# A GRU, attention and FFN block on one core: the gate table kept in fp32 and split on GpSimd, four tokens at a time

## The chip, the cores and the metric

The kernel runs on one core of a Trainium2 chip. The metric is device time in microseconds (us), median of three runs. The core's engines work side by side and wait for each other through semaphores: TensorE (PE, matmuls), VectorE (DVE), ScalarE (ACT), GpSimd (POOL) and SyncE (SP, which issues the DMAs).

## What is computed

The reference takes x (4 sequences of 256 tokens, 256 wide) and a condition vector for each sequence. A GRU runs over the 256 tokens and starts from the condition:

```python
def cell(h, x):
    gi = x @ W_ih + b_ih
    gh = h @ W_hh + b_hh
    i_r, i_z, i_n = jnp.split(gi, 3, axis=-1)
    h_r, h_z, h_n = jnp.split(gh, 3, axis=-1)
    r = jax.nn.sigmoid(i_r + h_r)
    z = jax.nn.sigmoid(i_z + h_z)
    n = jnp.tanh(i_n + r * h_n)
    h_new = (1.0 - z) * n + z * h
    return (h_new, h_new)
...
x = x + _L0_attn_ref(_L0_cond_ref(cond, x, W_ih, W_hh, b_ih, b_hh), Wq, Wk, Wv, Wo, ...)
x = x + _L0_ffn_ref(_L0_cond2_ref(x, 1, ...), router_w, wg, wu, wd)
```

The states go through a causal differential attention (16 heads, with rotary embedding), then come a pooled conditioning with a layer norm, and a mixture of 8 experts with quantised weights.

## The kernel before

The GRU is a chain of 256 steps, and its input part, gi, needs no chain. The kernel computes gi for all tokens as a gate table, `gtab`, and adds it in each step by a small matmul into PSUM. To keep fp32 accuracy with 16-bit matmuls, every fp32 number is split into parts: the gate table into three bf16 parts (high, middle, low, side by side as the last index of `gtab`), W_hh into two fp16 parts (`whp`), Wq, Wk and Wv into three bf16 parts (`wqp`). W_hh and the state are scaled by powers of two that come from their largest absolute values.

**Set-up (everything ahead of the first step).** SP issues the loads in one queue: W_hh whole, the condition broadcast to all partitions, the biases, all constants `cf` (with the identity that transposes need), x in four pieces, W_ih, Wq, Wk, Wv, then the late ones. DVE takes the largest absolute value of W_hh in each partition (L786) and of the condition (L789); GpSimd joins the first over partitions by `partition_all_reduce` (L440); DVE makes the scales (L797 to L805) and the biases, scales and splits W_hh (L814 to L817), casts some constants (L820 to L824), splits the bias row `btab`, and prepares the first state (L836 to L841). PE transposes x (L1203) and ACT copies it to SBUF (L575). The gate table is 12 pieces of 128 rows x 512 columns (128 tokens of 4 sequences): 6 row groups, for each of the two halves of the tokens. For one piece `input_gates` (L1207) issues matmuls into a bank, ACT writes bank plus bias as the high part into `gtab` (L581), DVE forms the remainder in fp32 (`remainder`, L847), ACT casts it as the middle part (L585), DVE subtracts that and writes the low part (`third`, L852). Six pieces, the first 128 tokens, are made before the first step.

**Iterations.** U = 8 steps make an iteration of a software pipeline. Iteration 0 runs the GRU alone, iterations 1 to 16 run it beside attention over at most 128 keys (L = 128), 17 to 31 beside attention over up to 256 keys (L = 256), and two more without GRU drain attention. Each engine's stream is written out by hand: `schedule` calls its `iteration`, and for step s the calls stand in a fixed order. In iteration 0 the other six pieces of the gate table are made: PE has `input_gates(6 + s)` after its step, ACT has `split(6 + s)`, DVE `remainder(6 + s)` and `third(5 + s)`; steps 6 and 7 also have PE's transposes of Wk2, Wo2 and the router (`late_transposes`) and DVE's copies of them. GpSimd splits Wq, Wk and Wv (`split_projections`), k = 0 during set-up and k = 1 as iteration 0 begins.

**One step.** PE adds W_hh h to the three gate banks (`step`: R at L1311, or L1293 when the parts are packed side by side, then Z at L1293 and N at L1321), ACT and DVE do the gates and the new state, and DVE writes it as two fp16 parts: the first by a scan (L885 hp), which releases `hi_new`, the second at L916, which releases `h_rdy`. PE's three *_in functions start a bank of the next step with its gates: `reset_in`, `update_in`, `candidate_in`. Other instructions that the prediction names are ACT's tanh for the reset gate (`d0n`, L607), DVE's rescaling of the update gate (L904) and its multiplication for attention (`join`, L962).

**The gates of eight steps.** PE reads gates from a small buffer `gblk` for the 8 steps of an iteration. GpSimd fills its halves (four steps each) from `gtab` by one copy each (`refill`, L461), at its stages 1 and 5, and releases `ga_rdy` or `gb_rdy`. GpSimd's stage s starts when step s - 1 has released `h_rdy`; it first does attention's work (`queries`, L509, among others). PE waits for `ga_rdy` and `gb_rdy` in `reset_in` of steps 0 and 4 of an iteration. In iterations with L < 256 `reset_in` of step s + 1 stands right behind the matmuls of step s; with L = 256 it stands behind that stage's attention work.

Of the kernel before, what the change touches and what calls it, by code (L numbers as in the profile page):

```python
# [72 lines left out]
def adaln_attn_ffn(nc, x, cond, W_ih, W_hh, b_ih, b_hh, Wq, Wk, Wv, Wo, lq1, lk1, lq2, lk2, ln_w, ln_b,  # L73
                   rms_w, Wk2, Wo2, gamma, beta, router, wg, wu, wd, consts, out):
    with ExitStack() as ctx:
# [49 lines left out]
        bc = sb("bc", [P, 2, 6])  # L125
# [4 lines left out]
        condb = view(ar_cond, 0, [B * D])  # L130
# [6 lines left out]
        grem = view(ar_in, 0, [4, 512])  # L137
        gtab = view(ar_gates, 0, [T + U, 3, 8, 3], BF16)
# [96 lines left out]
        MH, PH, SH, MW, MWA, PW, SW, SS, INV, NSH, RINV, SWH, HINV = (sc[:, i:i + 1] for i in range(13))  # L235


        ld = {n: sem("ld_" + n) for n in ("const", "x", "whh", "wih", "cond", "bias", "qkv", "late")}
# [7 lines left out]
        mw_all = sem("mw_all")  # L246
        gi_mm, gi_rd = sem("gi_mm"), sem("gi_rd")
        g_r1, g_p2, g_p3 = sem("g_r1"), sem("g_p2"), sem("g_p3")
        wqp_rdy = sem("wqp_rdy")
# [39 lines left out]
        def _(sp):  # L289
            rows = lambda w: w.rearrange("(c p) n -> p c n", p=P)  # L290
            sp.dma_start(whh[:], rows(W_hh)).then_inc(ld["whh"], 16)
            sp.dma_start(condb[:], cond.rearrange("b d -> (b d)").partition_broadcast(P)).then_inc(ld["cond"], 16)
# [4 lines left out]
            sp.dma_start(cf[:], consts).then_inc(ld["const"], 16)  # L297
            for b in range(B):
                sp.dma_start(xtb[b:P:B, :, :], x[b].rearrange("(j t) h -> t j h", t=32)).then_inc(ld["x"], 16)
            sp.dma_start(wih[:], rows(W_ih)).then_inc(ld["wih"], 16)  # L300
            for i, w in enumerate((Wq, Wk, Wv)):
                sp.dma_start(wqkv[:, :, i * D:(i + 1) * D], rows(w)).then_inc(ld["qkv"], 16)
# [97 lines left out]

        def g_at(c):

            m, hf = c % 6, c // 6
            return gtab[:, hf * P:(hf + 1) * P, m // 2, (m % 2) * B:(m % 2) * B + B, :]

        tb4 = lambda ap: ap.rearrange("p (t b) -> p t b", b=B)


        @block.gpsimd
        def _(pool):  # L410
# [13 lines left out]
            g.memset(eps[:], 1e-8).then_inc(init, 1)  # L424
            g.memset(zeros[:], 0.0).then_inc(init, 1)
# [4 lines left out]
            g.memset(ones1[:], 1.0).then_inc(init, 1)  # L430
# [4 lines left out]
            pool.wait_ge(init, 14)  # L435
# [3 lines left out]
            pool.wait_ge(scales, 1)  # L439
            g.partition_all_reduce(MWA, MW, P, RMAX).then_inc(mw_all, 1)  # L440

            pool.wait_ge(scales, 4)
            pool.wait_ge(ld["qkv"], 48)
            def split_projections(k):
                link(g.tensor_scalar(wqkv[:, k], wqkv[:, k], HINV, None, ALU.mult))
                link(g.tensor_copy(wqp[:, k, 0], wqkv[:, k]))
                link(g.tensor_tensor(wqkv[:, k], wqkv[:, k], wqp[:, k, 0], ALU.subtract))
                link(g.tensor_copy(wqp[:, k, 1], wqkv[:, k]))
                g.tensor_tensor(wqp[:, k, 2], wqkv[:, k], wqp[:, k, 1], ALU.subtract).then_inc(wqp_rdy, 1)

            split_projections(0)

            pool.wait_ge(g_p3, 6)
            g.tensor_copy(gblk[:, 0:4], gtab[:, 0:4]).then_inc(ga_rdy, U)
            g.tensor_copy(gblk[:, 4:8], gtab[:, 4:8]).then_inc(gb_rdy, U)
            split_projections(1)
# [61 lines left out]
            def iteration(i, recurrence, L, Lp, w, wt):  # L518
                v = counter(i)
                if isinstance(i, int) and i == 1:  # L520
                    pool.wait_ge(g_p3, 12)
                for s in range(U):
# [18 lines left out]
                    if s == 5 and recurrence:  # L541
                        refill(i, v, 0, U, ga_used, ga_rdy)
# [1065 lines left out]
```

## Time and profile before

| what | us |
|---|---|
| median of three runs | 821.17 (818.32 to 823.49) |
| the profiled execution, its own time | 824.03 |
| its span, first to last instruction | 822.2 |
| PE busy in the span | 735.4 (89%) |
| DVE busy | 679.0 (83%) |
| ACT busy | 496.0 (60%) |
| POOL busy | 275.3 (33%) |

Times in the rows are us from the start of the span unless marked ns. A busy PE includes matmuls that wait in the pipeline. The granted clock is the share of full speed that TensorE's clock was given. Spans on POOL are rough.

### The profile page before, as it was taken

What the parts mean: (1) busy time and instruction counts of PE and PEld (TensorE: products, weight loads), DVE (VectorE), ACT (ScalarE), POOL (GpSimd) and SP (SyncE); (2) the same over time, 40 slices, a digit from 0 to 9 for tenths busy, and PEclk for the clock granted to TensorE, in tenths of its full rate; (3) what the DMA queues carried; (4) which work ended last, traced back from release to release, by engine and by line L of the source; (5) the groups of instructions that cost most, each with busy time, mean ns of one, the idle gap of its engine ahead of it and who ended that gap; (6) DMA issues with size and microseconds to landing.
All of it is one profiled execution on the core that took longest, in us unless ns stands there. A gap on an engine that the chain in (4) does not pass through costs nothing.

```text
span 822.2 us, 38321 instructions
## 1 busy us (share of the span) xinstructions
PE 735.4 (89%) x12974; PEld 649.6 (79%) x12974; DVE 679.0 (83%) x3700; ACT 496.0 (60%) x1912; POOL 275.3 (33%) x659
## 2 busy tenths in 40 slices
PE   4357999999999999999999999999999997828985
PEld 2134899999999999999999999999989985615443
DVE  3855788888888888889899999999989977557695
ACT  2455377777777777776777777777655555125311
POOL 3330333434333343343333333333333330022430
PEclk9786599999999999999999999999999998655899
DMA  7100000000000000000000000000000000000000
GB/s 260 29 1 2 3 17 15 13 13 13 24 15 13 13 13 13 13 24 5 16 15 13 13 13 13 13 13 2 3 2 0 0 1 1 1 0 1 1 20 32
DMA packets 13201, 13.74 MB, mean 17 GB/s; under 512 B 2300, under 2 KB 12376, under 8 KB 13144
## 3 DMA queue, kind: packets, MB, share of 16 engines
q1 hardware_dynamic: 13144, 13.01, 5.0%
q8 instruction: 32, 0.52, 0.3%
q14 instruction: 25, 0.20, 0.1%
HBM read 11.96 MB, written 1.05 MB: 16 GB/s over the span
## 4 chain that ended last, share of the span: by engine, by line
PE 72%; DVE 15%; ACT 6%; issue 4%; DMA 1%; SPq 1%; POOL 0%; DVEq 0%; ACTq 0%; POOLq 0%
PE bank_A L1362 9%; PE bank_M L1349 6%; PE bank_R L1311 6%; PE bank_S L1349 6%; PE bank_Z L1293 5%; PE bank_O L1374 5%; PE bank_N L1321 5%; PE bank_P L1335 4%; PE bank_A L1365 3%; PE bank_R L1293 3%; PE bank_R L1260 2%; PE bank_O L1373 2%; DVE ar_x L1044 2%; ACT ar_gates L585 2%; ACT ar_gates L581 1%
## 5 line engine op out<-in xcount | busy, mean ns | idle before, releaser
L509 POOL TENSOR_TENSOR qb<-qT,cf 128x128 f32<-128x128 f32 x256 | 121.0, 474 | 169.9 <-DVE hp L916 165.2
L1362 PE MATMUL bank_A<-Cm,pr 128*128 128x64 f32 x768 | 128.1, 276 | 0.3 <-ACT As L625 0.3
L625 ACT COPY As<-bank_A 128x192 f32<-128x192 f32 (+1 forms) x256 | 88.3, 345 | 55.5 <-PE bank_A L1365 51.2
L1362 PEld LDWEIGHTS bank_A<-Cm,pr 128*128 128x128 f32 x768 | 106.1, 192 | 17.5 <-DVE Cm L962 0.8
L1293 PE MATMUL bank_Z<-hp,whp 128*128 128x32 f16 x2048 | 93.1, 184 | 0.0
L1374 PE MATMUL bank_O<-As 128*128 128x64 f32 x512 | 92.3, 262 | 0.0
L1321 PE MATMUL bank_N<-hp,whp 128*128 128x16 f16 x2048 | 89.4, 173 | 0.0
L1311 PE MATMUL bank_R<-hp,whp 128*128 128x32 f16 x2192 | 81.4, 182 | 1.7 <-DVE hp L885 1.6
L609 ACT ACTIVATE tz<-zsum 128x8 f32<-128x8 f32 x256 | 54.3, 212 | 41.9 <-DVE zsum L885 41.9
L1374 PEld LDWEIGHTS bank_O<-As 128*128 128x128 f32 x512 | 78.4, 193 | 0.3 <-issue 0.2
L611 ACT ACTIVATE d1h<-nsum 128x8 f32<-128x8 f32 x256 | 55.7, 218 | 31.9 <-DVE nsum L885 29.2
L1349 PE MATMUL bank_S<-ar_k,qb 128*128 128x128 f32 (+1 forms) x256 | 72.6, 366 | 0.4
L1349 PE MATMUL bank_M<-ar_k,qb 128*128 128x128 f32 (+1 forms) x256 | 72.7, 366 | 0.0
L1365 PE MATMUL bank_A<-cf,ar_v 128*128 128x128 f32 x256 | 71.6, 280 | 0.0
L1311 PEld LDWEIGHTS bank_R<-hp,whp 128*128 128x128 f16 x2192 | 68.6, 96 | 3.0 <-DVE hp L885 2.1
L1293 PEld LDWEIGHTS bank_Z<-hp,whp 128*128 128x128 f16 x2048 | 70.6, 96 | 0.0
L975 DVE TENSOR_REDUCE AT<-om 128x8 f32<-128x64 f32 x256 | 68.9, 269 | 1.4
L1321 PEld LDWEIGHTS bank_N<-hp,whp 128*128 128x128 f16 x2048 | 69.8, 96 | 0.0
L885 DVE TENSOR_TENSOR_SCAN nsum<-d0n,bank_N 128x48 f32<-128x48 f32 x256 | 64.0, 250 | 5.8
L916 DVE TENSOR_TENSOR hp<-h,hp 128x8 f16<-128x8 f32 x256 | 44.6, 174 | 28.6 <-DVE h L885 2.3
L962 DVE TENSOR_TENSOR Cm<-selL,rl 128x64 f32<-128x64 f32 x256 | 67.1, 262 | 0.1
L885 DVE TENSOR_TENSOR_SCAN zsum<-d0z,bank_Z 128x24 f32<-128x24 f32 x256 | 51.7, 202 | 16.3 <-PE bank_Z L1293 12.4
(348 smaller groups left out, 2167.6 us busy)
## 6 DMA issues: line engine op xcount, KB each, us to landing
ar_att<-in_L_ffn_wg SPq DMA_DIRECT2D x8, 256.0 KB, 2.7
ar_att<-in_L_ffn_wu SPq DMA_DIRECT2D x8, 256.0 KB, 2.6
ar_att<-in_L_ffn_wd SPq DMA_DIRECT2D x8, 256.0 KB, 2.7
xtb<-in_x SPq DMA_DIRECT2D x4, 256.0 KB, 5.3
out<-ar_v SPq DMA_DIRECT2D x32, 32.0 KB, 1.8
ar_whh<-in_L_cond_W_hh SPq DMA_DIRECT2D x1, 768.0 KB, 4.8
ar_wih<-in_L_cond_W_ih SPq DMA_DIRECT2D x1, 768.0 KB, 7.0
cf<-in_consts SPq DMA_DIRECT2D x1, 571.0 KB, 5.5
```

The costliest lines, as they stand in the source:

```text
L509: g.tensor_tensor(qb[:, n % 4], qT[:, h, :, b].unsqueeze(1).broadcast_to([P, SM, U]), C["qmask"].unsqueeze(2).broadcast_to([P, SM, U]), AL ...
L625: a.copy(As[:, p, 0:w], bA[:, 0:w]).then_inc(at_cp, 1)
L885: scan = lambda o, d0, d1: nc.vector.tensor_tensor_scan(flat(o), flat(d0), d1, 0.0, ALU.mult, ALU.add)
L962: TT(Cm[:, p], selL[:], rl[:, p:p + 1].broadcast_to([P, 64]), ALU.mult).then_inc(c_rdy, 1)
L975: nc.vector.tensor_reduce(AT[:, h].rearrange("p (q b) -> p q b", b=B)[:, :, b], om[:, n % 2].rearrange("p h q -> p q h"), AX_X, ALU.add).t ...
L1293: last = mm(to[:, :, :, 0:2], w(g, m, k, wp), h[:, k, :, 1:3].unsqueeze(1).broadcast_to([P, wide // 8, B, 2]), start=False, stop=(k == KC ...
L1311: last = mm(copies(bR, wide // B)[:, :, o:o + B], w(0, m, k, wp), h[:, k, :, part].unsqueeze(1).broadcast_to([P, wide // B, B]), start=Fal ...
L1321: last = mm(bN[:, o:o + 24].rearrange("p (b d c) -> p b d c", d=2, c=3)[:, :, :, 0:2], w(2, m, k, wp), h[:, k, :, 1:3].unsqueeze(2).broadc ...
L1349: mm(bank[:, 0:L], qb[:, n % 4].rearrange("p h q -> p (h q)"), kT[:, h, b, 0:L], start=True, stop=False, skip_group_check=True)
L1362: mm(bA[:, c * 64:(c + 1) * 64], pr[:, n % 2, c * P:(c + 1) * P], Cm[:, n % 2], start=True, stop=True)
L1365: nc.tensor.transpose(bA[:, o:o + P], vT[:, h, b, L - P:L], ident).then_inc(at_mm, 1)
L1374: mm(bO[:, 0:64], As[:, n % 2, w:w + P], As[:, n % 2, w - 64:w], start=(L == P), stop=True).then_inc(o_mm, 1)
```

## The change

Set-up: W_hh is loaded in two halves with a semaphore each; the identity is loaded on its own, the remaining constants after x; the first 32 tokens of each sequence (`x0`) are loaded ahead of W_ih, the other tokens behind it. The maxima no longer use GpSimd: DVE reduces both halves of W_hh and the transposed condition to columns, PE turns the three columns into rows (behind the transposes of `x0`), DVE reduces the rows, PE spreads the two results to all partitions by a matmul with ones, and DVE makes the scales from that. ACT makes the high part of one half of W_hh with the scale applied, DVE the rest in fused instructions. GpSimd prepares the first state and the bias table; the casts of constants move to GpSimd's stages 0 to 4 of iteration 0.

Gate table: `gtab` is fp32, written by ACT alone (bank plus bias). Its 18 pieces are 6 row groups for tokens 0 to 31 (before the first step), for tokens 32 to 127 (iteration 0, steps 0 to 5) and for tokens 128 to 255 (iteration 1, steps 0 to 5). PE's transposes of x follow in the same order. GpSimd now makes the three bf16 parts of four tokens by four instructions (high, rest, middle, low) straight into `gblk`: for the second half at its stages 0, 1 and 2, for the first half at stages 5, 6 and 7. Each waits for the one before by a semaphore. The wait for `ga_rdy` and `gb_rdy` is a function of its own, `block_in`; for L < 256 it keeps its place, for L = 256 it moves ahead of `update_in`.

Projections: ACT (high, middle) and DVE (remainder, low) split Wq, Wk and Wv in six slices during iteration 0, where GpSimd did it. The transposes of Wk2, Wo2 and the router, and DVE's copies, move to the first iteration without GRU.

```diff
-            pool.wait_ge(scales, 1)
-            g.partition_all_reduce(MWA, MW, P, RMAX).then_inc(mw_all, 1)
...
-            def refill(i, v, h, k, used, rdy):
-                pool.wait_ge(used, v(k))
-                g.tensor_copy(gblk[:, 4 * h:4 * h + 4], gtab[:, bass.ds(i * U + (U + 4 * h), 4)]).then_inc(rdy, U)
+            def high(h, src, n):
+                g.tensor_copy(blk(h)[:, :, :, :, 0], src).then_inc(g_high[h], U)
+                pool.wait_ge(g_high[h], n)
+            def rest(h, src, n):
+                g.tensor_tensor(grem[:, h], src, blk(h)[:, :, :, :, 0], ALU.subtract).then_inc(g_rest[h], U)
+                pool.wait_ge(g_rest[h], n)
+            def middle(h, n):
+                g.tensor_copy(blk(h)[:, :, :, :, 1], grem[:, h]).then_inc(g_mid[h], U)
+                pool.wait_ge(g_mid[h], n)
+            def low(h, rdy):
+                g.tensor_tensor(blk(h)[:, :, :, :, 2], grem[:, h], blk(h)[:, :, :, :, 1], ALU.subtract).then_inc(rdy, U)
...
-                    if s == 1 and recurrence and not (isinstance(i, int) and i == 0):
-                        refill(i - 1, v, 1, 0, gb_used, gb_rdy)
-                    if s == 5 and recurrence:
-                        refill(i, v, 0, U, ga_used, ga_rdy)
+                    if recurrence and not (isinstance(i, int) and i == 0):
+                        if s == 0:
+                            pool.wait_ge(gb_used, v(0))
+                            high(1, refill(i - 1, 1), v(U))
+                        if s == 1:
+                            rest(1, refill(i - 1, 1), v(U))
+                            middle(1, v(U))
+                        if s == 2:
+                            low(1, gb_rdy)
+                    if recurrence:
+                        if s == 5:
+                            pool.wait_ge(ga_used, v(U))
+                            high(0, refill(i, 0), v(2 * U))
+                            rest(0, refill(i, 0), v(2 * U))
+                        if s == 6:
+                            middle(0, v(2 * U))
+                        if s == 7:
+                            low(0, ga_rdy)
...
+            def place_gates(c):
+                act.wait_ge(gi_mm, c + 1)
+                a.activation(g_at(c), tb4(g_bank(c)), ACT.Identity, bias=biasc[:, c % 6:c % 6 + 1]).then_inc(gi_rd, 1)
...
+            def first_iteration(s):
+                if s < 6:
+                    place_gates(6 + s)
+                else:
+                    act.wait_ge(xt_mm, s - 2)
+                    a.copy(xT[:, s - 6, 4 * P:], (bM, bS)[s - 6][:]).then_inc(xt_cp, 1)
+                if s < 6:
...
+                    a.activation(wq_slice(s, 0), wqkv_slice(s), ACT.Identity, scale=HINV).then_inc(wq_hi, 1)
+                if 1 <= s < 7:
+                    act.wait_ge(wq_rem, s)
+                    a.copy(wq_slice(s - 1, 1), wqkv_slice(s - 1)).then_inc(wq_mid, 1)
...
                     if isinstance(i, int) and i == 0:
+                        if s == 0:
+                            pe.wait_ge(xt_cp, 3)
                         if s < 6:
                             input_gates(6 + s)
+                        else:
...
+                            turn_rest(s - 6)
+                    if isinstance(i, int) and i == 1:
+                        if s == 0:
+                            pe.wait_ge(wqp_rdy, 6)
+                            pe.wait_ge(casts, 5)
+                        if s < 6:
+                            input_gates(12 + s)
```

## Rows read from the trace of the kernel before

**Rows 1.** Stretches of the span: set-up, iteration 0, iteration 1, rest with 128 keys, 256 keys.
```profile
0.00:46.15 46.15, 16.98 (x49) 8.87 (x50) 29.55 (x56) 17.75 (x17) 14.41 (x29) 0.85 0.39 129
46.15:86.13 39.98, 29.17 (x400) 19.37 (x397) 23.54 (x86) 19.05 (x40) 7.96 (x8) 0.76 0.01 1
86.13:101.48 15.35, 14.55 (x305) 13.39 (x306) 10.39 (x62) 5.70 (x29) 5.15 (x14) 0.53 0.02 4
101.48:373.50 272.02, 269.68 (x6242) 260.81 (x6241) 241.79 (x1574) 200.15 (x890) 108.17 (x288) 1.00 0.05 15
373.50:665.10 291.60, 289.58 (x5346) 269.89 (x5345) 265.49 (x1645) 204.23 (x820) 105.28 (x283) 1.00 0.03 8
```

**Rows 2.** The chain of work that ended last, end of the set-up: start, us, what.
```profile
42.95 2.41 DVE ar_gates L852 x2
45.49 0.43 POOL gblk L454
```

**Rows 3.** The timeline of the set-up: start, us, engine, line, what, idle before.
```profile
5.52 1.75 DVE L786 TENSOR_REDUCE sc<-ar_whh 128x1 f32<-128x1536 f32 x1 [5.52 <-DMA ar_whh<-in_L_cond_W_hh]
...
11.46 1.11 PE L1203 MATMUL bank_S<-cf,xtb 128*128 128x128 f32 x4 [2.44 <-DMA xtb<-in_x]
...
16.19 0.38 POOL L440 PARTITION_ALL_REDUCE sc<-sc  x1 [9.78 <-DMA wqkv<-in_L_attn_Wv]
...
16.68 0.15 DVE L797 TENSOR_SCALAR sc<-sc 128x1 f32<-128x1 f32 x1 [7.14 <-POOL sc L440]
...
23.50 2.60 POOL L445 TENSOR_SCALAR wqkv<-wqkv,sc 128x768 f32<-128x768 f32 x1 [6.93 <-issue]
```

**Rows 4.** Groups of instructions by form in the set-up: busy us, mean ns, idle before.
```profile
L847 DVE SCALAR_TENSOR_TENSOR ar_in<-bank_S,biasc,ar_gates 128x512 f32<-128x512 f32 x2 | 1.5, 747 | 0.0
...
L448 POOL CAST wqp<-wqkv 128x768 bf16<-128x768 f32 x1 | 0.9, 860 | 0.1
...
L575 ACT COPY ar_x<-bank_S 128x512 f32<-128x512 f32 x1 | 0.6, 585 | 10.6 <-PE bank_S L1203 10.6
```

**Rows 5.** Groups of instructions of the whole span.
```profile
L642 ACT ACTIVATE ar_att<-ar_att,wlim,wsi 128x256 f32<-128x256 f32 x48 | 28.8, 601 | 2.7 <-DVE wsi L986 2.7
...
L461 POOL COPY gblk<-ar_gates 128x288 bf16 (+1 forms) x63 | 27.0, 428 | 17.8 <-DVE hp L916 17.8
```

**Rows 6.** The timeline of one step of iteration 0: PE's gates, ACT behind them.
```profile
56.52 1.96 PE L1212 MATMUL bank_S<-ar_x,ar_wih 128*128 128x512 f32 x4
...
58.52 1.39 ACT L581 ACTIVATE ar_gates<-bank_S,biasc 128x512 bf16<-128x512 f32 x1 [0.47 <-PE bank_S L1212]
...
59.65 1.39 ACT L585 CAST ar_gates<-ar_in 128x512 bf16<-128x512 f32 x1
...
60.80 0.26 ACT L607 ACTIVATE d0n<-bank_R 128x8 f32<-128x8 f32 x1
```

**Rows 7.** The timeline of step 7 of iteration 7: GpSimd's stage 7, PE's next `reset_in`.
```profile
207.38 0.46 POOL L509 TENSOR_TENSOR qb<-qT,cf 128x128 f32<-128x128 f32 x1 [1.27 <-DVE hp L916]
...
208.03 0.22 PE L1260 MATMUL bank_R<-gblk,SI 128*128 128x8 bf16 x3
```

**Rows 8.** The timeline: DVE instructions that start inside one of GpSimd, three places.
```profile
52.05 1.64 POOL L449 TENSOR_TENSOR wqp<-wqkv,wqp 128x768 bf16<-128x768 f32 x1
...
52.90 0.83 DVE L904 TENSOR_SCALAR d0h<-tz 128x8 f32<-128x8 f32 x1
...
207.50 0.42 DVE L962 TENSOR_TENSOR Cm<-selL,rl 128x64 f32<-128x64 f32 x1
...
209.65 0.37 POOL L467 COPY hist<-hp 128x128 f16<-128x128 f16 x1 [0.47 <-DVE hp L916]
209.65 0.21 DVE L962 TENSOR_TENSOR Cm<-selL,rl 128x64 f32<-128x64 f32 x1
```

**Rows 9.** The timeline with 256 keys: the state's second part, then PE's next step.
```profile
504.81 0.17 DVE L916 TENSOR_TENSOR hp<-h,hp 128x8 f16<-128x8 f32 x1
...
505.04 0.37 PE L1293 MATMUL bank_R<-hp,whp 128*128 128x32 f16 x8
```

More of the change, by code:

```diff
@@ L290, in _ @@
             rows = lambda w: w.rearrange("(c p) n -> p c n", p=P)
[L291 to L292 removed]
+            for k in range(KC):
+                sp.dma_start(whh[:, k], W_hh[k * P:(k + 1) * P, :]).then_inc(ld[f"whh{k}"], 16)
+            sp.dma_start(C["ident"], consts[:, 0:P]).then_inc(ld["ident"], 16)
             for k in range(KC):
@@ new lines, in low, with first_casts @@
+            def low(h, rdy):
+                g.tensor_tensor(blk(h)[:, :, :, :, 2], grem[:, h], blk(h)[:, :, :, :, 1], ALU.subtract).then_inc(rdy, U)
+            pool.wait_ge(gi_rd, 6)
+            for h, rdy in ((0, ga_rdy), (1, gb_rdy)):
+                src = gtab[:, 4 * h:4 * h + 4]
+                high(h, src, U)
+                rest(h, src, U)
+                middle(h, U)
+                low(h, rdy)
+            def first_casts(s):
+                if s == 0:
+                    pool.wait_ge(ld["const"], 16)
+                    g.tensor_copy(identb[:], C["ident"]).then_inc(casts, 1)
+                if s == 1:
+                    g.tensor_copy(maskb[:], C["causal"]).then_inc(casts, 1)
+                if s == 2:
+                    g.tensor_copy(trib[:], C["tri"]).then_inc(casts, 1)
+                if s in (3, 4):
+                    e = slice(4 * (s - 3), 4 * (s - 3) + 4)
+                    g.tensor_copy(eselb[:, e], C["ident"][0:E, e].unsqueeze(2).broadcast_to([E, 4, P])).then_inc(casts, 1)
@@ L1207, in input_gates, with turn_x @@
-            def input_gates(c):
-                m, hf = c % 6, c // 6
-                if c >= 4:
-                    pe.wait_ge(g_r1, c - 3)
+            def turn_x(out, tile, k):
+                return nc.tensor.transpose(out, xtb[:, tile, k * P:(k + 1) * P], ident)
+            pe.wait_ge(ld["x0"], 16 * B)
+            for k in range(KC):
+                last = turn_x(bS[:, k * P:(k + 1) * P], 0, k)
+            last.then_inc(xt_mm, 1)
+            pe.wait_ge(col_max, 3)
+            for i, col in enumerate((MW0, MW1, MH)):
+                last = nc.tensor.transpose(bN[0:1, i * P:(i + 1) * P], col, ident)
@@ L1238, in _, with turn_rest @@
-            pe.wait_ge(whp_rdy, KC + 7)
-            pe.wait_ge(init, 16)
+            pe.wait_ge(ld["x"], 16 * B)
+            pe.wait_ge(gi_rd, 4)
+            for k in range(KC):
+                for tile in range(1, 4):
+                    last = turn_x((bP, bS)[k][:, (tile - 1) * P:tile * P], tile, k)
+                last.then_inc(xt_mm, 1)
+            def turn_rest(k):
+                for tile in range(4, NT):
+                    last = turn_x((bM, bS)[k][:, (tile - 4) * P:(tile - 3) * P], tile, k)
+                last.then_inc(xt_mm, 1)
```

334 lines of the change are left out of this document (177 added, 157 removed).

## The prediction

> **What bounds the kernel now.** I read the table of stretches first. In both long stretches PE is busy 269.68 of 272.02 us and 289.58 of 291.60 us at full clock, so they are bound by PE; the three stretches in front are not: the set-up takes 46.15 us with PE busy 16.98, iteration 0 takes 39.98 us, iteration 1 15.35 us [rows 1]. Next the chain that ended last: the set-up ends with DVE's low parts (L852), then GpSimd's copy to `gblk` [rows 2], so the reader is to see that the first step waits for a table of 128 tokens although it needs eight. The timeline says why that work starts late: DVE waits 7.14 us for the maximum that GpSimd joins over partitions at 16.19, though W_hh was there at 5.52; x is there only at 11.46 [rows 3]. In iteration 0 one piece of gates is a loop over three engines: gates 1.96 us on PE, high part 1.39 and middle part 1.39 on ACT, and only behind them the tanh that frees PE's next `reset_in` [rows 6]. Last the rows where GpSimd meets DVE and PE [rows 7 to 9], because the change gives GpSimd work in every iteration.
>
> **Set-up.** The new chain has these links. (a) Loads: x0 is small and lies behind W_hh and a few short loads; W_hh landed at 5.52 us whole [rows 3], some six issues more put x0 at about 7.8. W_ih is issued at about 6.2 and, taking as long as W_hh did from the start, lands at about 11.0. (b) Maxima: transposes of x0 and of three columns, two row reductions, the matmul with ones and five small DVE instructions, the small ones 0.15 us each [rows 3] plus a wait: scales at about 11.0. (c) From there side by side: ACT's high part of half of W_hh, 768 columns against 0.60 us for 256 with a scale [rows 5], 1.6 us, to 12.7; PE's six pieces of 128 columns, a quarter of 1.96 us each [rows 6], from 11.0 to 14.0; DVE's two scalings and four fused instructions (0.75 us for 512 columns [rows 4]), 3.2 us, to 14.4; GpSimd's ten small instructions at some 0.35 with their waits, to 14.6. ACT then writes six pieces of gates and is done at about 14.7. (d) GpSimd's four instructions for four tokens, 96 columns each. A subtraction of 128 columns took 0.46, of 768 1.64 [rows 7, 8], which makes 0.40 for 96; a cast took 0.86 for 768 [rows 4] and cannot cost less than the 0.2 that is left of the copy's 0.43 for 288 [rows 5], say 0.27. With three waits 1.6 us: gates ready at 16.3, the first step at about 17. Gain 46.15 - 17 = **29 us**. Bounds: 15.5 if every link overlaps better, 24 if GpSimd's first instruction stands still again as L445 did for 6.93 us [rows 3]; gain 22 to 30.6.
>
> Those gaps before and behind the only custom instruction (9.78 and 6.93 us [rows 3]) are most of the hole, and the change takes it out. The Trainium skill (GPSIMD Engine Reference, Instruction dispatch) says that the first call of freshly loaded code pays a load of about 6 us with no instruction to show for it; the 6.93 us agrees. By that rule alone an ordinary instruction has nothing to load in the new set-up, and the 24 above falls away.
>
> **Iteration 0.** Six steps still carry gates, but 384 columns instead of 512, and ACT's queue changes. Loop before: 1.96 + 1.39 + 1.39 less overlap + tanh 0.26 and the reset, some 4.7 us between gates. Loop after: gates 384/512 of 1.96 = 1.47; ACT's write of 384 columns in fp32 between 0.45 (the contiguous 512 took 0.585 [rows 4]) and 1.05 (as slow as the strided 1.39 [rows 6]), I take 0.6, as fp32 runs of four are nearer to contiguous; the high part of a slice 0.6 [rows 5]; the middle part 0.4; tanh 0.26; reset and waits 0.4: 3.7 us at full clock. PE's clock was 0.76 here [rows 1]; at the lower of its two levels the gates cost 1.4 more. I take 3.9. First step 2.6 (nothing queued on ACT), five loops 19.5, the two steps with transposes of x 3.0 and 2.4: 27.5 us against 39.98, gain **12.5**. DVE's two new instructions in a step (about 0.4 each) hide beside ACT. Bounds: gain 5 (all at the lower level, slow write) to 15.
>
> **Iteration 1.** It now carries the other half: in six steps 512 columns, 1.96 us. ACT's write hides only in part, since the next tanh stands behind it: about 3.4 us a step against 15.35/8 = 1.9, and 0.5 more where the projections are too. That is 6 x 1.5 + 1 = +10 at full clock; the stretch ran at 0.53 [rows 1], and all at that level adds 6 x 1.96 more, +22. Entering from a busier iteration 0 I take **+12**.
>
> **The 29 iterations behind.** Before, two copies of 0.43 [rows 5] in GpSimd's 18 us; after, eight instructions, 2.7 us with waits. GpSimd has room, so three places count. First, stage 7 with 128 keys: GpSimd starts at 207.38 with `queries`, which ends at 207.84, and PE comes to the `reset_in` of the next step at 208.03 [rows 7]. `low` now lies between: 207.80 + 0.40 + a semaphore = 208.25, so PE, the bounding engine, loses 0.2 us. Queued behind that wait are score, turn and mix of the stage. 15 iterations, +3 us; bounds 0 to 6 (a subtraction of 0.3 or 0.6). Second, port sharing with DVE: L904, eight columns, took 0.83 until a GpSimd subtraction had ended, and L962 0.42 instead of 0.21 beside `queries` [rows 8]. Of the eight instructions four are subtractions. With 256 keys the state's second part is ready at 504.98 and PE starts at 505.04 [rows 9]: 0.06 us, which a semaphore takes, so no slack. That is stage 6; stages 4 to 7 are alike, and 0 to 3 start up to half a us later. There `low` at stage 7 and `rest` at stage 5 cost up to 0.2 each where they meet L962, 0.25 an iteration, 15 iterations: +4. Third, stages 0 to 2 hide the rest behind the projections. Sum **+7**, bounds 0 to 20. With 256 keys `block_in` stands behind the attention work, over 1 us later, and waits for nothing.
>
> What a GpSimd copy or cast does to DVE decides the upper bound. Row: at 209.65 a GpSimd copy and L962 start together, and L962 takes its normal 0.21 [rows 8]; so I charge nothing for casts. The Trainium skill (SBUF — State Buffer, Who interferes with whom) says that a DVE instruction with two SBUF inputs is blocked for the whole of a GpSimd instruction that reads SBUF. The copy and L962 are such a pair, and the trace does not agree with it; by the rule all eight instructions would count, the rival D below.
>
> **Tail.** Ten fp32 transposes, at most 0.28 us each (four in 1.11 [rows 3]), come into a stretch where PE is busy: 0 to 2.8, and half of that, **+1.5**; in iteration 0 they stood beside ACT.
>
> **Sum.** -29 - 12.5 + 12 + 7 + 1.5 = -21 us. Against the profiled execution, 824.03, that is 803; the median of the runs is 2.9 lower, 821.17, and what is timed is a median, so I forecast **800 us**. The sum of the ends: 782 to 830.
>
> **Rivals.** B, the set-up's gain is given back in iterations 0 and 1: PE stays at its lower level, iteration 0 gains 6, iteration 1 costs 22, the rest and the tail 8.5: -29 - 6 + 22 + 8.5 = -4.5, 817 us. For it: 0.76 and 0.53 in these stretches; against: those ran with PE idle a quarter of the time, and PE is now denser. C, GpSimd's new work is hidden wholly and PE runs at full clock: -29 - 15 + 9 + 1 = -34, 787 us. For it: GpSimd is 33% busy; against: 207.84 to 208.03 leaves no room for an instruction. E, the 6.93 us gap comes again before GpSimd's first arithmetic: 807 us. D, slower: each of the eight instructions holds up DVE's state chain, as L904's 0.83 and L962's 0.42 show. At 0.25 us each that is 8 x 0.25 x 31 = 62 us, less the other terms' 28: 855 us. It decides from 0.9 us an iteration, 28/31. Against it: four of the eight are copies with a cast, the early stages have slack, and the copy of [rows 8] held up nothing.
>
> **How the numbers follow.** Forecast 0.50, C 0.18, B 0.14, E 0.10, D 0.08. This kernel's measurement can tell about 1% from no change, 8 us. Faster by more than that are the forecast, C and E, 0.78; B is within it, 0.14; D is slower, 0.08. The range leaves out D and the tails of C and B: 786 to 818.
>
> **What would show it.** Right: the first step's R matmul at 16 to 19 us; no hole on GpSimd before it; iteration 0 in 26 to 31 us, iteration 1 in 25 to 31 with six steps of 3 us or more; in iterations 2 to 16 PE waiting 0.1 to 0.4 us for GpSimd at the `reset_in` behind step 7, and the 18.1 us of an iteration (272.02/15) become 18.3 to 18.5; with 256 keys 19.4 (291.60/15) become 19.7 or so. Wrong: a first step behind 22 us (loads or GpSimd), iteration 1 over 35 us (clock), or iterations longer by 0.9 us (D).

## The result and the profile after

The changed kernel takes 788.98 us (median of four runs, 788.42 to 790.56) against 821.78 (818.32 to 823.49): a ratio of 0.961, 95% interval 0.957 to 0.964. That is 32.8 us, where the forecast had 21. The profiled execution took 788.9 us with a span of 787.1, so 35.1 us less span than before.

The page of the changed kernel: the span, busy time by engine, and the clock granted to TensorE in 40 slices.

```profile
span 787.1 us, 38709 instructions
...
PE 723.5 (92%) x13003; PEld 643.7 (82%) x13003; DVE 652.9 (83%) x3669; ACT 481.1 (61%) x1921; POOL 327.0 (42%) x860
...
PEclk9999999999999999999999999999999998755999
```

POOL has 52 us more to do and the span is shorter: it is not the bound. The slices of the clock are full until the drain.

The stretches of the changed kernel: set-up, iteration 0, iteration 1, iterations 2 to 16 (128 keys), 17 to 30 (256 keys). Columns: length, busy time of PE, PEld, DVE, ACT and POOL with their counts, granted clock, DMA share, GB/s.

```profile
0.00:18.05 18.05, 8.40 (x46) 7.03 (x47) 7.43 (x25) 5.57 (x12) 10.79 (x38) 1.00 0.76 258
18.05:40.99 22.94, 18.75 (x342) 13.88 (x340) 13.60 (x72) 12.31 (x45) 4.66 (x13) 1.00 0.15 36
40.99:64.60 23.61, 23.04 (x384) 16.28 (x385) 12.27 (x76) 9.95 (x40) 7.29 (x21) 1.00 0.01 2
64.60:338.12 273.52, 267.25 (x6180) 257.71 (x6179) 242.16 (x1561) 197.40 (x883) 134.88 (x375) 1.00 0.05 15
338.12:612.74 274.62, 273.23 (x5055) 255.01 (x5053) 250.55 (x1549) 195.26 (x779) 126.16 (x350) 1.00 0.03 9
```

Before these are held against [rows 1], one bound of mine must be put right. I ended iteration 0 of the kernel before at 86.13 us; that is the R matmul of step 9, not of step 8. Ended at the right step, the two iterations of the kernel before read:

```profile
46.15:82.69 36.54, 26.50 (x344) 16.94 (x341) 20.50 (x72) 18.51 (x37) 7.67 (x7) 0.78 0.01 2
82.69:101.48 18.79, 17.22 (x361) 15.81 (x362) 13.43 (x76) 6.24 (x32) 5.45 (x15) 0.52 0.01 3
```

(So an iteration 1 of eight steps took 18.79 us and not 15.35, and it ran nearly all at the lower of the clock's two levels, 1.2 GHz, which the profile shows as 0.50.) The end of the 128 keys was set one step late too: iterations 2 to 16 took 269.67 us and 17 to 30 took 274.32. With that, the terms of the sum:

| stretch | predicted | measured |
|---|---|---|
| set-up, to the first step's R matmul | -29 | -28.1 (46.15 to 18.05) |
| iteration 0 | -12.5 | -13.6 (36.54 to 22.94) |
| iteration 1 | +12 | +4.8 (18.79 to 23.61) |
| iterations 2 to 16 | +3 | +3.9 |
| iteration 17 to the last step's R matmul | +4 | +0.1 |
| behind it: the ten transposes; the x1 matmuls; the rest | +1.5 | +0.9; -3.3; +0.2 |
| sum | -21 | -35.1 |

The set-up of the changed kernel, where [rows 3] showed the holes (timeline: start, us, engine, line, what, idle before):

```profile
3.83 1.89 DVE L882 TENSOR_REDUCE sc<-ar_whh 128x1 f32<-128x768 f32 x2 [3.83 <-DMA ar_whh<-in_L_cond_W_hh]
...
7.59 0.69 PE L1276 MATMUL bank_S<-cf,xtb 128*128 128x128 f32 x2 [1.79 <-DMA xtb<-in_x]
...
10.43 1.23 PE L1296 MATMUL bank_A<-ar_x,ar_wih 128*128 128x128 f32 x4
...
11.73 0.60 POOL L470 TENSOR_SCALAR h<-bc,sc 128x8 f32<-128x8 f32 x1 [5.57 <-DVE sc L904]
...
15.97 0.34 POOL L488 CAST gblk<-ar_gates 128x96 bf16<-128x96 f32 x1 [0.30 <-ACT ar_gates L667]
...
17.44 0.39 POOL L503 TENSOR_TENSOR gblk<-grem,gblk 128x96 bf16<-128x96 f32 x1
...
17.89 0.23 PE L1359 MATMUL bank_R<-gblk,SI 128*128 128x8 bf16 x3 [1.32 <-POOL gblk L503]
```

GpSimd's first arithmetic waits for DVE's scales and for nothing else: no stretch of idle time without a releaser stands ahead of it.

One step of iteration 0, the loop of [rows 6]:

```profile
24.83 1.54 PE L1296 MATMUL bank_O<-ar_x,ar_wih 128*128 128x384 f32 x4
...
26.41 0.58 ACT L667 ACTIVATE ar_gates<-bank_O,biasc 128x384 f32<-128x384 f32 x1 [0.73 <-PE bank_O L1296]
...
26.88 0.50 ACT L686 ACTIVATE wqp<-wqkv,sc 128x256 bf16<-128x256 f32 x1
...
27.28 0.39 ACT L689 CAST wqp<-wqkv 128x256 bf16<-128x256 f32 x1
...
27.58 0.18 ACT L708 ACTIVATE d0n<-bank_R 128x8 f32<-128x8 f32 x1
...
27.90 0.22 PE L1359 MATMUL bank_R<-gblk,SI 128*128 128x8 bf16 x3 [0.67 <-ACT d0n L708]
```

From one reset to the next (24.74 to 27.90) it takes 3.16 us, 3.1 in the mean of the loops, where the prediction took 3.9. The reader is to see that each instruction of ACT starts 0.1 us before the row above it ends.

Step 7 of iteration 8, with 128 keys, where [rows 7] had `queries` and PE's reset alone:

```profile
190.00 0.47 POOL L576 TENSOR_TENSOR qb<-qT,cf 128x128 f32<-128x128 f32 x1 [1.03 <-DVE hp L994]
...
190.43 0.40 POOL L503 TENSOR_TENSOR gblk<-grem,gblk 128x96 bf16<-128x96 f32 x1
190.47 0.19 DVE L963 TENSOR_TENSOR_SCAN zsum<-d0z,bank_Z 128x24 f32<-128x24 f32 x1
...
190.88 0.23 PE L1359 MATMUL bank_R<-gblk,SI 128*128 128x8 bf16 x3 [0.28 <-POOL gblk L503]
```

PE stands still for 0.28 us for `low`. Step 7 of iterations 3 to 15 takes 2.37 us in the mean, before 2.11; the other seven steps differ by 0.05 or less.

### The profile page after: what moved, and what is told of

The parts are those of the page before. It is cut to its first block, busy times and chain, and to the rows that moved or that the text cites. A ratio compares the mean times of both kernels' runs of the same rounds, so it can differ in the third digit from the quotient of the medians.

```text
span 787.1 us, 38709 instructions
## 1 busy us (share of the span) xinstructions
PE 723.5 (92%) x13003; PEld 643.7 (82%) x13003; DVE 652.9 (83%) x3669; ACT 481.1 (61%) x1921; POOL 327.0 (42%) x860
## 4 chain that ended last, share of the span: by engine, by line
PE 72%; DVE 15%; issue 5%; ACT 4%; POOL 2%; SPq 1%; DMA 1%; DVEq 0%; POOLq 0%; ACTq 0%
PE bank_A L1461 9%; PE bank_M L1448 6%; PE bank_R L1410 5%; PE bank_S L1448 5%; PE bank_O L1473 5%; PE bank_Z L1392 5%; PE bank_N L1420 5%; PE bank_P L1434 4%; PE bank_R L1392 3%; PE bank_A L1464 3%; PE bank_O L1472 2%; PE bank_R L1359 2%; DVE ar_x L1117 2%; DVE nsum L963 2%; PE bank_A L1494 1%
## 5 line engine op out<-in xcount | busy, mean ns | idle before, releaser
L1461 PEld LDWEIGHTS bank_A<-Cm,pr 128*128 128x128 f32 x768 | 105.9, 192 | 17.6 <-DVE Cm L1040 1.0
L1410 PE MATMUL bank_R<-hp,whp 128*128 128x32 f16 x2192 | 79.7, 182 | 1.1 <-DVE hp L963 1.1
L1040 DVE TENSOR_TENSOR Cm<-selL,rl 128x64 f32<-128x64 f32 x256 | 73.4, 287 | 0.0
L994 DVE TENSOR_TENSOR hp<-h,hp 128x8 f16<-128x8 f32 x256 | 44.8, 175 | 27.5 <-DVE h L963 0.3
```

The lines of the kernel that those rows point to most:

```text
L1040: TT(Cm[:, p], selL[:], rl[:, p:p + 1].broadcast_to([P, 64]), ALU.mult).then_inc(c_rdy, 1)
L1410: last = mm(copies(bR, wide // B)[:, :, o:o + B], w(0, m, k, wp), h[:, k, :, part].unsqueeze(1).broadcast_to([P, wide // B, B]), start=Fal ...
L1461: mm(bA[:, c * 64:(c + 1) * 64], pr[:, n % 2, c * P:(c + 1) * P], Cm[:, n % 2], start=True, stop=True)
```

## The experiments

Every kernel starts from the changed one. Medians stand beside its 788.98 us, ratios beside its 0.961; step and iteration lengths are taken from R matmul to R matmul in one trace each. In the nine traces whose set-up is that of the changed kernel the first R comes between 17.66 and 19.54 us, so a single trace tells the set-up's length to a us or so.

**The join of the maximum.** The column maxima of W_hh are joined by GpSimd again:

```diff
+            pool.wait_ge(col_max, 3)
+            g.partition_all_reduce(MWA, MW, P, RMAX).then_inc(state_0, 1)
...
-            for i, col in enumerate((MW0, MW1, MH)):
+            for i, col in enumerate((MWA, MWA, MH)):
```

> The maximum of W_hh is joined over the partitions by GpSimd's all-reduce again, everything else as in the changed kernel. Theory 1 (the set-up's gain is the two gaps around the one custom instruction, 9.78 us before it and 6.93 us behind it): the all-reduce ends at about 16.6 us, the next arithmetic of GpSimd starts at about 23.5 instead of 11.73, and the first step's R matmul comes at 29 to 31 us instead of 18.05; with iterations 0 and 1 as they are, 800 to 803 us. Theory 2 (the gain comes from the loads that are issued in another order and from the table of 32 tokens alone; the join costs its 0.38 us): first R at 18 to 19 us, 789 to 790 us. Theory 3, on top of 1: PE has been idle for some 10 us more ahead of the first step, so iteration 0 starts at the lower clock and takes 2 to 5 us more than its 22.94.

804.98 us (802.28 to 806.01), ratio 0.978 (0.974 to 0.981). The first R comes at 30.41 us. GpSimd's timeline:

```profile
13.62 0.38 POOL L468 PARTITION_ALL_REDUCE sc<-sc  x1 [7.45 <-issue]
26.01 0.32 POOL L472 TENSOR_SCALAR h<-bc,sc 128x8 f32<-128x8 f32 x1 [12.01 <-issue]
```

An instruction of 0.38 us has idle time of 7.45 and 12.01 us around it that the profile puts down to no releaser (the second in part to the scales, ready at 17.6; the 8.4 us behind them have none). The first R stands where theory 1 put it. Theory 3 is seen in the stretches (ahead of the first step, and behind it):

```profile
26.00:30.20 4.20, 1.01 (x2) 0.14 (x2) 0.00 (x0) 0.00 (x0) 3.40 (x15) 0.50 0.44 124
30.41:35.00 4.59, 4.59 (x72) 3.19 (x70) 1.23 (x7) 1.16 (x5) 1.79 (x6) 0.50 0.01 4
35.00:40.00 5.00, 4.32 (x61) 3.04 (x59) 2.73 (x13) 2.53 (x10) 0.20 (x1) 0.87 0.00 0
```

PE was idle for 5.5 us ahead of 28.5, the clock stood at the lower level, and the first steps ran at it: iteration 0 took 24.74 us instead of 22.94 (a little under what was expected), and iteration 1, entered at the lower level again, 25.52 instead of 23.61.

**The second pieces ahead of the first step.** The six pieces of 96 tokens move from iteration 0 into the set-up:

```diff
+            pe.wait_ge(xt_cp, 3)
+            for c in range(6, 12):
+                input_gates(c)
...
-                        if s < 6:
-                            input_gates(6 + s)
-                        else:
+                        if s >= 6:
```

> The six pieces of 96 tokens stand ahead of the first step instead of in iteration 0 (table of 128 tokens made before the first step, as in the kernel before). Theory 1 (within a step the gates lie mostly beside the recurrence's own chain, so moving them out of the set-up is a gain of its own): first R at 26 to 27.5 us instead of 18.05, iteration 0 takes 18 to 20 us instead of 22.94, total +4 to +6, 793 to 795 us. Theory 2 (PE pays for the gates wherever they stand): first R at 26 to 27.5, iteration 0 at 14 to 15, total 788 to 790 us.

790.89 us (789.33 to 791.58), ratio 0.961 (0.958 to 0.964): 1.9 us more, with runs that overlap, so no difference that can be told. First R at 25.83 (+7.8), iteration 0 18.05 (-4.9), net +2.9 in the trace; iteration 0 is as theory 1 had it, but the two theories expected +4 to +6 and -1 to +1 in all, and neither was met. Iteration 0 as a stretch:

```profile
25.83:43.88 18.05, 14.44 (x320) 12.37 (x315) 14.22 (x72) 9.92 (x40) 4.41 (x8) 0.62 0.11 31
```

Without the gates PE has gaps and the clock falls to 0.62 in the mean; so what the moved matmuls free is not their full time.

**Both of these together.** The two edits above in one kernel.

> Both parts of the set-up undone: GpSimd's all-reduce joins the maximum of W_hh, and the six pieces of 96 tokens stand ahead of the first step. Theory 1 (the two run beside each other: GpSimd stands still from 14.0 to 26.0 us behind the all-reduce in any case, and PE and ACT make the six pieces meanwhile): first R at 30 to 31.5 us, as with the join alone. Theory 2 (the two prices add): 38 to 38.5 us. What is then left to the 46.15 us of the kernel before is the price of a table in three parts made by ACT and DVE, and of the order of the loads: 15 us by theory 1, 8 us by theory 2.

798.01 us (two runs of this one), ratio 0.970 (0.967 to 0.973), 7 us faster than with the join alone. First R at 32.65: of the 7.8 us of the second pieces all but 2.2 hide behind the gap on GpSimd, closer to theory 1. So in the changed kernel the join costs 12.4 us by itself, 6.8 on top of the pieces, and both together 14.6. Of the 46.15 us of the kernel before 13.5 belong to what neither edit puts back: the table in three parts made by ACT and DVE in the set-up, DVE's share of the small set-up work, GpSimd's splitting of the projections beside it, and the order of the loads. These weren't taken apart. Nor is 12.4 us the join's share of the 28.1, as the kernel before has another path; the account below says why.

**The wait in stage 7, first try.** `low` moves one stage ahead:

```diff
                         if s == 6:
                             middle(0, v(2 * U))
-                        if s == 7:
                             low(0, ga_rdy)
```

> The third part of the first four tokens (low) is made in stage 6 instead of stage 7. Theory 1 (iterations 3 to 15 are longer by 0.26 us each because PE waits at the reset behind step 7 for this one instruction): step 7 of iterations 3 to 15 falls from 2.368 us back to about 2.11, total -3.5 to -4, 785 to 785.5 us. Theory 2 (GpSimd is late as a whole in that half, and stage 6 with the values has no room): the wait moves to the values or the queries, step 7 stays above 2.3 us, 788 to 790 us.

790.24 us (788.29 to 791.12), ratio 0.959 (0.957 to 0.962). Step 7 falls to 2.28 us only; that is below theory 2's 2.3, and theory 1's 2.11 is missed by far. PE's wait is gone; the timeline shows what came in its place:

```profile
189.41 0.40 POOL L503 TENSOR_TENSOR gblk<-grem,gblk 128x96 bf16<-128x96 f32 x1
189.49 0.37 DVE L962 TENSOR_TENSOR_SCAN hp<-d0h,d1h 128x24 f16<-128x24 f32 x1
...
189.99 0.71 PE L1409 MATMUL bank_R<-hp,whp 128*128 128x32 f16 x16
```

The scan that makes the new state takes 0.37 us instead of 0.20: it ends 0.05 us behind the subtraction. In iterations 3 to 15 it takes 0.38 us in the mean in this stage. Iterations 2 to 16 are 1.4 us shorter in this trace, which the median does not show; the same trace is longer in places that the edit does not touch (1.7 us in the x1 stretch, see the transposes below). The port price of the prediction is real; it is paid where the subtraction lies beside an instruction of the chain.

**The wait in stage 7, second try.** `low` stays in stage 7 but goes ahead of `queries`, a place that lies neither behind them nor beside the state scan:

```diff
+                    if s == 7 and recurrence:
+                        low(0, ga_rdy)
                     if un:
                         queries(v, s, un[0])
...
-                        if s == 7:
-                            low(0, ga_rdy)
```

> The third part of the first four tokens stays in stage 7 but stands ahead of the queries in GpSimd's order, not behind them. Theory 1 (two prices lie here: the wait of PE, 0.26 us, if it comes late, and DVE's state scan, 0.17 us, if it lies beside that scan as in stage 6; at the head of stage 7 it lies beside neither, and the queries that it delays by 0.5 us are wanted only a stage later): step 7 of iterations 3 to 15 falls from 2.368 us to 2.09 to 2.13, total -3.4 to -4, 785 to 786 us. Theory 2 (the queries or DVE's join for the values come late in its place): step 7 or step 0 keeps 0.15 us or more of it, 787.5 to 790 us.

784.87 us (783.82 to 787.66), ratio 0.954 (0.952 to 0.957). Step 7 takes 2.10 us.

```profile
188.36 0.39 POOL L503 TENSOR_TENSOR gblk<-grem,gblk 128x96 bf16<-128x96 f32 x1 [0.99 <-DVE hp L994]
188.47 0.36 DVE L1040 TENSOR_TENSOR Cm<-selL,rl 128x64 f32<-128x64 f32 x1
...
188.70 0.47 POOL L576 TENSOR_TENSOR qb<-qT,cf 128x128 f32<-128x128 f32 x1
...
188.99 0.22 PE L1359 MATMUL bank_R<-gblk,SI 128*128 128x8 bf16 x3
```

PE's reset names no releaser any more. `Cm` is held up as in [rows 8], and has time for it. Theory 1 holds.

**No splitting at all.**

```diff
-                            high(0, refill(i, 0), v(2 * U))
-                            rest(0, refill(i, 0), v(2 * U))
+                            g.tensor_copy(blk(0)[:, :, :, :, 0], refill(i, 0)).then_inc(ga_rdy, U)
...
-                        if s == 6:
-                            middle(0, v(2 * U))
-                        if s == 7:
-                            low(0, ga_rdy)
```

> Left out: in the loop GpSimd makes only the high part of each four tokens, one instruction as in the kernel before; the other two parts keep the values of the first tokens. Theory 1 (the splitting costs the wait at stage 7 and next to nothing else): -3.7 to -4.5, 784.5 to 785.5 us, iterations 17 to 30 unchanged within 0.05 us each. Theory 2 (the splitting also costs DVE at the shared port): iterations 17 to 30 are 0.2 us or more shorter each, 780 to 782 us.

785.44 us (785.26 to 786.08), ratio 0.955 (0.952 to 0.957). Iterations 17 to 30 take 19.68 us in the mean against 19.62, so not shorter: theory 2 falls. Against theory 1's 0.05 they are 0.07 longer, in steps 3 and 4. That is not the splitting: in stage 3 DVE's `join` (L1040) takes 0.34 us here instead of 0.21, as it starts inside a GpSimd instruction of attention (`qT`), and so it does in the traces with the join of the maximum and without the third pieces (0.34 and 0.33), whose edits do not touch this loop. Why some traces fall this way is open. Taking six of eight instructions away gains no more than moving one of them did.

**Four more subtractions an iteration.**

```diff
+                    if recurrence and not (isinstance(i, int) and i == 0) and s % 2 == 1:
+                        g.tensor_tensor(gx[:], grem[:, 1], blk(1)[:, :, :, :, 1], ALU.subtract).then_inc(row_mm, 2)
+                        pool.wait_ge(row_mm, v(s - 6))
```

> Added: four more subtractions of 96 columns on GpSimd in each of the 30 iterations behind the first, at the end of its work in stages 1, 3, 5 and 7; their result goes nowhere. By the places in the trace of the changed kernel three of the four would lie beside DVE's scan, its second scan or the low part with 128 keys, and two with 256 keys. Theory 1 (a GpSimd subtraction costs DVE only what it overlaps of the state chain, some 0.1 to 0.2 us where it does): with 128 keys 0.2 to 0.6 us an iteration, with 256 keys 0.05 to 0.3, total +4 to +13, 793 to 802 us. Theory 2 (every GpSimd instruction holds up the chain, 0.25 us each): 1.0 us an iteration, +30, 819 us. Theory 3 (none does): +0 to +1, 789 to 790.5 us.

799.64 us (798.62 to 799.93), ratio 0.971 (0.968 to 0.975): 10.7 us more. Iterations 3 to 15 are 0.34 us longer, 18 to 26 0.28: theory 1. Where the price shows is telling: in stage 1 with 128 keys the state scan took 0.41 us instead of 0.20, yet step 1 stayed at 2.44 us, as PE's projections stand in it; step 3, which has none, went from 2.23 to 2.41.

**ACT's order in iteration 0.**

```diff
-                if s < 6:
-                    place_gates(6 + s)
-                else:
+                if 1 <= s < 7:
+                    place_gates(5 + s)
+                if s >= 6:
...
+                if between:
+                    between(u)
                 act.wait_ge(z_sum, v(u + 1))
```

(`between` makes the middle part of the slice before.)

> ACT's queue in iteration 0 only: the middle part of a slice stands between two tanhs of the step, and the write of a piece of gates comes one step later, behind the last tanh, with the high part behind it. Theory 1 (in iteration 0 PE's gates lie beside the recurrence and what is on the path is ACT's queue, 0.66 us from the end of the R matmuls to d0n's tanh): iteration 0 falls from 22.94 us to 19 to 20.5 us, total -2.5 to -4, 785 to 787 us. Theory 2 (PE's gates set the step and ACT hides beside them): iteration 0 stays at 22 us or more, 788 to 790 us.

783.61 us (782.96 to 785.80), ratio 0.953 (0.950 to 0.956). Iteration 0:

```profile
18.57:37.16 18.59, 17.89 (x343) 13.76 (x339) 14.47 (x72) 12.34 (x44) 5.23 (x13) 1.00 0.18 37
```

It is 4.35 us shorter, more than theory 1 gave it. Held against the 18.05 us without any gates, at 0.62 of the clock, the reader sees that the six pieces, 9.2 us of matmuls, are now almost free: they fill PE's gaps and the clock stays at the upper level. What iteration 0 would take without them at full clock was not measured.

**The third pieces left out.**

```diff
-                    if isinstance(i, int) and i == 1 and s < 6:
-                        place_gates(12 + s)
...
-                        if s < 6:
-                            input_gates(12 + s)
```

> Left out: the six pieces of gates for tokens 128 to 255, their matmuls on PE and their writes on ACT in iteration 1; the table holds zeros there, set by four memsets on GpSimd in iteration 0. Theory 1 (with these pieces PE is busy 23.04 of 23.61 us in iteration 1, so they cost what PE takes for them, less the slack that the recurrence leaves): with them left out iteration 1 takes 14.5 to 16.5 us at full clock, total -7 to -9, 780 to 782 us. Theory 2 (the pieces also keep PE at its upper clock level; without them iteration 1 falls to the lower one, as before): granted clock 0.5 to 0.6 in it, 18 to 19 us, total -4.5 to -5.5, 783.5 to 784.5 us. Theory 3, the price that the prediction set (1.5 us for each of six steps and 1 more, at full clock): 13 to 14 us, 779 us.

783.23 us (782.16 to 784.79), ratio 0.953 (0.950 to 0.957). Iteration 1:

```profile
40.58:58.32 17.74, 16.68 (x361) 15.43 (x361) 12.68 (x77) 6.37 (x34) 7.27 (x21) 0.62 0.01 3
```

It takes 17.74 us, 5.9 less, with the clock at 0.62: near theory 2, a little under its range, as the clock stood at the upper level for longer than in the kernel before (0.52). The pieces' 11.8 us of matmuls (six of 1.96) cost half of that. What iteration 1 would take without them at full clock was not measured.

**The transposes back in iteration 0.**

```diff
+                                for c in range(3):
+                                    late_transposes(c)
...
-                    if not recurrence and L and s < 3:
-                        if s == 0:
-                            pe.wait_ge(ld["late"], N_LATE)
-                        late_transposes(s)
```

> The ten transposes of the two small weights and the router stand in the last step of iteration 0 again instead of behind the last GRU step. Theory 1 (the 2 to 3 us that the changed kernel gained behind the last step are PE's clock level there, which differs from profile to profile of the same code: 155.8 to 158.7 us from the last step's R to the end so far): that stretch takes 155 to 158 us, iteration 0 is 1.5 to 3 us longer, total +1 to +2.5, 790 to 791.5 us. Theory 2 (the transposes in the drain keep the clock up, and that is the gain): the stretch takes 158.5 to 160 us with a granted clock of 0.55 to 0.65 in its first 25 us, total +3.5 to +5, 792.5 to 794 us.

790.29 us (788.89 to 791.39), ratio 0.962 (0.959 to 0.964). From the last step's R to the end 155.3 us, iterations 0 and 1 together 2.1 longer: theory 1. The stretch of the x1 matmuls (attention's output times Wo) in the kernel before:

```profile
700.17:716.54 16.37, 14.34 (x47) 11.82 (x47) 9.61 (x11) 1.62 (x2) 0.00 (x0) 0.65 0.00 0
```

The same stretch in the changed kernel:

```profile
668.14:681.18 13.04, 11.43 (x47) 9.50 (x47) 9.61 (x11) 1.63 (x2) 0.00 (x0) 0.79 0.01 1
```

In the kernel with `low` in stage 6:

```profile
668.62:683.33 14.71, 11.93 (x47) 9.99 (x47) 9.61 (x11) 1.63 (x2) 0.00 (x0) 0.78 0.00 1
```

In this kernel, without transposes ahead of it:

```profile
669.12:682.16 13.04, 10.45 (x47) 8.83 (x47) 9.61 (x11) 1.63 (x2) 0.00 (x0) 0.87 0.00 1
```

The same 47 matmuls take 13.04 us with the transposes ahead of them or without, and 14.71 in a kernel that differs from the changed one only far from there. The 3.3 us of the table go with the clock in that stretch, not with the transposes, and with the place where it falls rather than its mean (0.79 and 0.78 in the changed kernel and with `low` in stage 6). At the lower level for the first 5.4 us the stretch of the changed kernel still takes 13.04, with DVE busy all that time; with `low` in stage 6 that level comes back for 3.4 us from 678.46, and in the kernel before for 6.8 from 708.15. The other traces of changed kernels have 13.03 or 13.04 us. The transposes themselves cost 0.9 (from the last R to the first x1 matmul 37.2 us without them, 38.1 with). Whether the kernel before runs there at the lower level every time stays open, as one trace of it is all there is.

**The two good edits together.** `low` ahead of the queries, and ACT's order.

> Both edits together: the third part ahead of the queries in stage 7, and ACT's order of iteration 0. Theory 1 of each holds and they add up, since one acts in iteration 0 and the other behind iteration 2: 781 to 783 us. If only one of them holds: 785 to 787 us.

779.85 us (779.53 to 781.25), ratio 0.948 (0.945 to 0.951). The gains add up (4.1 and 5.4 us apart, 9.1 together); this version beats both kernels, by 9 us and by 42.

## Why the prediction came out as it did

**Set-up: place right, size right, cause wrong.** The first R at 18.05 stands in the predicted 16 to 19, and rival E's gap did not come: GpSimd's first arithmetic follows the scales at 11.73. The Trainium skill (GPSIMD Engine Reference, Instruction dispatch) says that the first call of freshly loaded code pays a load of about 6 us with no instruction to show for it. The trace agrees in so far as no ordinary instruction paid it here; with the join put back, 7.45 us stand ahead of the custom instruction and 8.4 between the scales and the ordinary one behind it.

The step that failed is that the two gaps around the custom instruction "are most of the hole". In the kernel before only the first lay on the path, where DVE waited 7.14 us [rows 3]. Behind the second GpSimd split the projections, was done at 31.37 and then waited 14.13 us for DVE's table:

```profile
29.73 1.64 POOL L449 TENSOR_TENSOR wqp<-wqkv,wqp 128x768 bf16<-128x768 f32 x1
29.84 1.56 DVE L837 CAST hp<-h 128x8 f16<-128x8 f32 x1
...
45.49 0.42 POOL L454 COPY gblk<-ar_gates 128x288 bf16<-128x288 bf16 x1 [14.13 <-DVE ar_gates L852]
```

So at most 7.1 of the 28.1 us are the join's. Put back, it costs 12.4 because in the changed kernel the first state and the first gates stand behind it on GpSimd. The prediction also left out what the first two rows show: the splitting held up DVE on the path of the kernel before. Four casts of eight columns (L828, L830, L832, L837) took 4.5 us together there, and each ended 0.04 us or less behind the GpSimd instruction beside it; at the 0.2 us of their neighbours, my estimate is that 3.7 us of that were waiting. That the first step waited for 128 tokens instead of eight, the other reading of the prediction, is not shown to cost anything by itself: with the 96 tokens back in the set-up of the changed kernel the total is 790.89 against 788.98.

**Iteration 0: the loop was sized too long.** The 27.5 us forecast became 22.94, outside the 26 to 31 that was to show the step right; the term -12.5 came close by luck, because the wrong bound gave it 39.98 to start from. Three things made 3.1 us of 3.9. The clock was 1.00, not mixed, which I had charged 0.2; ACT's four instructions are 1.65 us long and not 1.86; and I added their durations, though each starts 0.1 us before the one ahead of it ends. The Trainium skill says the same (ScalarE: Activation LUTs, What ACT_TABLE_LOAD costs): ACTIVATEs behind one another overlap by about 93 ns. The trace agrees, 26.41 + 0.58 against 26.88. What the 13.6 us gained here are made of was not taken apart; that ACT's order lies on the path is shown, by the 4.35 us that another order gave.

**Iteration 1: the step that failed most.** The prediction put 3.4 us steps against 15.35/8 = 1.9 and added the clock as a danger. The true basis was 18.79 us for eight steps, and it already held the price of the lower level (0.52). The denser PE of the change ran at 1.00 (23.04 us busy of 23.61), so the new matmuls' 11.8 us came to 4.8 net; leaving them out gave 5.9 back and the clock fell to 0.62. Rival B had the sign of that effect reversed; against it the prediction had noted that PE is now denser, and then took +12 all the same. Of the 7.2 us by which the term is off, 3.4 are that basis and 3.7 the length itself, 27.35 forecast and 23.61 measured. The 3.4 us cancel between iterations 0 and 1, as the wrong bound moved one step from the one to the other.

**The wait at the reset: right.** 0.2 us was predicted at step 7, 0.26 measured, only there; moving one instruction took it away.

**The port with 256 keys: the stall came, its price did not.** +4 us was charged for `low` in stage 7 and `rest` in stage 5 where they meet DVE's `join`, because the prediction saw no slack between the state's second part and PE [rows 9]. In stage 7 they do meet: `join` (L962, now L1040) takes 0.32 us in the mean of iterations 18 to 26, before 0.20; in stage 5 it takes 0.20 both times.

```profile
413.68 0.39 POOL L503 TENSOR_TENSOR gblk<-grem,gblk 128x96 bf16<-128x96 f32 x1
...
413.82 0.32 DVE L1040 TENSOR_TENSOR Cm<-selL,rl 128x64 f32<-128x64 f32 x1
...
414.65 0.20 DVE L963 TENSOR_TENSOR_SCAN hp<-d0h,d1h 128x24 f16<-128x24 f32 x1
```

But DVE has slack between `join` and the state scan, which the prediction did not look at. The scan takes 0.20 us in both stages in all of these iterations, before and after, the state's second part starts 1.97 us behind the R of step 7 (before 1.96), and iterations 17 to 30 grew by 0.3 us in all. The stall on the scan itself exists (0.37 with `low` in stage 6), but here the subtraction ends at 414.07, ahead of the scan; that could have been laid out from the timeline's starts and wasn't. Rival D, the same stall at every instruction, falls: four more subtractions cost 0.3 us an iteration, not 1.0.

**Tail.** The transposes cost 0.9 of the 1.5. The x1 matmuls' 3.3 us were not foreseen, and are not shown to come from the change.

Set against the profiled execution, the sum of 803 was 14 us long (788.9): 8 from iterations 0 and 1 together (-0.5 against -8.8), 4 from the port, 4 from the tail, less 1 each from the set-up and the wait. Going from the profiled execution to the median took off 3. The 788.98 us lie nearer to rival C's 787 than to the forecast's 800. Of C's two conditions PE's full clock held and the hiding of GpSimd's work did not, so C came this near by luck too. The ends that the terms name, with 10 and 22 for iteration 1, add up to 786 and 839 and not to 782 and 830.

## What to carry to other kernels

Before pricing an instruction that is added to an engine with time to spare, lay its start and end beside the chain of the other engines: the same 0.4 us subtraction cost 0.26 us behind the queries, 0.17 beside the state scan and nothing ahead of the queries. An experiment that puts an old piece back prices it in the new kernel: the join cost 12.4 us there and at most 7.1 in the old one, where another path was the long one. Matmuls put into PE's gaps of a latency-bound loop can be nearly free (9.2 us of them took 0.5 here, against a loop whose clock had fallen to 0.62), as long as no other engine's queue carries their result on the path and the clock stays up. And check a stretch's first and last step before building a difference on it.

## What the runs showed of the hardware

A GpSimd instruction holds up some DVE instructions and not others. The state scan, whose inputs `d0h` and `d1h` both lie in SBUF, took 0.37 us beside a subtraction; the scan `zsum`, with one input in a PSUM bank, started inside `low` at 190.47 and took 0.19. The Trainium skill draws this line (SBUF — State Buffer, Who interferes with whom): outside DVE's two-port modes an instruction with at most one SBUF input does not contend, one with two contends with a GpSimd instruction that reads SBUF, and whichever issues first blocks the other. These rows agree, and a copy is no exception, as the prediction took it to be from [rows 8]. There the copy and L962 start at the same 209.65; where the copy of the same kernel starts 0.06 us earlier, L962 is held up:

```profile
371.56 0.29 POOL L467 COPY hist<-hp 128x128 f16<-128x128 f16 x1 [0.42 <-DVE hp L916]
371.62 0.31 DVE L962 TENSOR_TENSOR Cm<-selL,rl 128x64 f32<-128x64 f32 x1
```

Nor are casts free, for which the prediction charged nothing: beside the GpSimd cast at 376.38 in the changed kernel the same DVE instruction took 0.31 us instead of 0.20. One SBUF input is no safeguard either: L904 took 0.83 us beside a subtraction [rows 8], and the cast L837 of eight columns 1.56. In which mode of DVE these two ran, no row here shows.

The clock: with PE idle for 5.5 us ahead of it the first stretch ran at 0.50, with no such gap at 1.00; and taking the gates out of an iteration lowered its clock from 1.00 to 0.62, in iteration 0 and in iteration 1 alike.
